# Two attention-and-routing edits: the value products of an attention in two parts, and one-hot rows compared in 16 bits

## The edit

In the first attention `attend` takes one key chunk instead of both, and the eight half products of a sample go one to each unit, between the unit's two score products: those of group 0 to u = 3 and 4, and so on, the last three in the next step. ScalarE's copies of the groups move to the start of the units 4, 6, 0 and 2. In the routing the four reductions that sum the one-hot rows become three additions of bf16 tensors over all samples, and the numbers that the lane and tile rows are compared with are cast once to 16 bits (`tile_no16`).

```diff
+        by_three = step_region.carve([C, B, 3, E], BF16)
+        by_two = step_region.carve([C, B, E], BF16)
...
+        tile_no16 = step_region.carve([128, LIST], F16)
...
-            def attend(b, r, g):
-                pe.wait_ge(exp_done, 8 * b + 2 * g + 2)
-                if not (is_first(b) and g == 0):
-                    pe.wait_ge(pv_copied, 4 * b + g)
-                for c in range(KC):
-                    for j in range(4):
-                        mm = pe.matmul(...)
-                mm.then_inc(pv_ready, 1)
+            def attend(b, r, g, c):
+                if c == 0:
+                    pe.wait_ge(exp_done, 8 * b + 2 * g + 2)
+                    if not (is_first(b) and g == 0):
+                        pe.wait_ge(pv_copied, 4 * b + g)
+                for j in range(4):
+                    mm = pe.matmul(...)
+                if c == KC - 1:
+                    mm.then_inc(pv_ready, 1)
...
                     if ahead:
                         score(b + 1, r + 1, 2 * u)
+                    if now and u >= 3:
+                        attend(b, r, (u - 3) // 2, (u - 3) % 2)
+                    if behind and u < 3:
+                        attend(b - 1, r - 1, (u + 5) // 2, (u + 5) % 2)
+                    if ahead:
                         score(b + 1, r + 1, 2 * u + 1)
...
                         keyed(b, r, u)
-                        if u in (3, 5, 7):
-                            attend(b, r, (u - 3) // 2)
...
-                        if u == 0:
-                            attend(b - 1, r - 1, 3)
...
ScalarE:
                 for u in range(8):
+                    if now and u in (4, 6):
+                        copy_group(b, (u - 4) // 2)
+                    if behind and u in (0, 2):
+                        copy_group(b - 1, 2 + u // 2)
                     if now and u == 0:
                         first_part(b, 1)
...
-                    if behind and u == 0:
-                        copy_group(b - 1, 3)
-                    if now and u in (3, 5, 7):
-                        copy_group(b, (u - 3) // 2)
...
VectorE, routing:
-                    taken = dve.tensor_reduce(taken_by[:, bs, :], one_hot[:, bs, :, :].rearrange("p b j e -> p b e j"), AX.X, ALU.add)
-            taken.then_inc(routed_to, 1)
+            dve.tensor_tensor(by_three[:, :, :, :], one_hot[:, :, 0:3, :], one_hot[:, :, 3:6, :], ALU.add).then_inc(routed, 1)
...
+            dve.tensor_tensor(by_two[:, :, :], by_three[:, :, 0, :], by_three[:, :, 1, :], ALU.add).then_inc(routed, 1)
...
+            dve.tensor_tensor(taken_by[:, :, :], by_two[:, :, :], by_three[:, :, 2, :], ALU.add).then_inc(routed_to, 1)
...
+            dve.tensor_copy(tile_no16[:, :], tile_no)
...
-                    dve.tensor_scalar(lane_hot[:, k, j, :], tile_no[:, 0:128], lane_f[:, bass.ds(b * TOP + j, 1)], None, ALU.is_equal)
-                    last = dve.tensor_scalar(tile_hot[:, k, j, :], tile_no, tile_f[:, bass.ds(b * TOP + j, 1)],
+                    dve.tensor_scalar(lane_hot[:, k, j, :], tile_no16[:, 0:128], lane_f[:, bass.ds(b * TOP + j, 1)], None, ALU.is_equal)
+                    last = dve.tensor_scalar(tile_hot[:, k, j, :], tile_no16[:, :], tile_f[:, bass.ds(b * TOP + j, 1)],
                                              token[:, bass.ds(b, 1)], ALU.is_equal, ALU.mult)
```

More of the change, by code:

```diff
@@ L251, in program @@
         picked = step_region.carve([C, 4, TOP, E])
+        step_region.taken = scratch
+        by_three = step_region.carve([C, B, 3, E], BF16)
+        by_two = step_region.carve([C, B, E], BF16)
         slot_of = more.rearrange("p b g h -> p b (g h)")
@@ L749, in keyed @@
                 mm.then_inc(st_ready, 1)
-            def attend(b, r, g):
-                pe.wait_ge(exp_done, 8 * b + 2 * g + 2)
-                if not (is_first(b) and g == 0):
-                    pe.wait_ge(pv_copied, 4 * b + g)
-                for c in range(KC):
-                    for j in range(4):
-                        mm = pe.matmul(ps[32 * j:32 * j + 32, PV, 0:T], v_b[:, r % RING, c, 4 * g + j, :],
-                                       probs[:, (2 * g + j // 2) % 4, j % 2, c, :], start=(c == 0), stop=(c == KC - 1))
-                mm.then_inc(pv_ready, 1)
+            def attend(b, r, g, c):
[4 more added lines that the diff above has]
+                for j in range(4):
+                    mm = pe.matmul(ps[32 * j:32 * j + 32, PV, 0:T], v_b[:, r % RING, c, 4 * g + j, :],
+                                   probs[:, (2 * g + j // 2) % 4, j % 2, c, :], start=(c == 0), stop=(c == KC - 1))
+                if c == KC - 1:
+                    mm.then_inc(pv_ready, 1)
             def turn_y(b, g):
@@ L808, in _ @@
             attention_steps(pe, step)
-            attend(B - 1, B - 1, 3)
+            for u in range(3):
+                attend(B - 1, B - 1, (u + 5) // 2, (u + 5) % 2)
             turn_y(B - 1, 2)
@@ L1180, in step @@
                         second_part(b + 1, 0)
-                    if behind and u == 0:
-                        copy_group(b - 1, 3)
-                    if now and u in (3, 5, 7):
-                        copy_group(b, (u - 3) // 2)
             attention_steps(act, step)
+            copy_group(B - 1, 2)
             copy_group(B - 1, 3)
@@ L1588, in _ @@
                                   chosen_f[:, bs, 0:TOP].unsqueeze(3).broadcast_to(shape), ALU.is_equal).then_inc(routed, 1)
-                dve.wait_ge(routed, 18 + n)
-                with nc.allow_low_precision("sums of zeros and ones"):
-                    taken = dve.tensor_reduce(taken_by[:, bs, :], one_hot[:, bs, :, :].rearrange("p b j e -> p b e j"), AX.X, ALU.add)
-            taken.then_inc(routed_to, 1)
-            done = 17 + B // QB
+            dve.wait_ge(routed, 17 + B // QB)
+            dve.tensor_tensor(by_three[:, :, :, :], one_hot[:, :, 0:3, :], one_hot[:, :, 3:6, :], ALU.add).then_inc(routed, 1)
+            dve.wait_ge(routed, 18 + B // QB)
+            dve.tensor_tensor(by_two[:, :, :], by_three[:, :, 0, :], by_three[:, :, 1, :], ALU.add).then_inc(routed, 1)
+            dve.wait_ge(routed, 19 + B // QB)
+            dve.tensor_tensor(taken_by[:, :, :], by_two[:, :, :], by_three[:, :, 2, :], ALU.add).then_inc(routed_to, 1)
+            done = 19 + B // QB
             dve.wait_ge(counted, 1)
```

## What the kernel has to compute

```python
# first attention, B=16, C=128, T=256, H=16, Dh=8
att = einsum('bhqd,bhkd->bhqk', Q, K) / sqrt(Dh) + b[0]
att = softmax(att * m + (1 - m) * -1e30)
y   = einsum('bhqk,bhkd->bhqd', att, V)

# routing, 2048 tokens, 64 experts, top 6
_, eidx = top_k(masked_scores, 6)
w = take_along_axis(scores, eidx, 1); w = w / w.sum(-1) * 2.5
h = relu2(einsum('th,ehi->tei', x2d, w1)) * route_w
routed = einsum('tei,eih->th', h, w2)
```

## The kernel as it stood

| | before |
|---|---|
| median of 3 runs | 1310.85 us |
| time of the profiled execution | 1298.76 us |
| its span in the trace | 1296.9 us |
| PE busy | 785.3 us (61%) |
| DVE busy | 706.8 us (54%) |
| ACT busy | 461.2 us (36%) |
| POOL busy | 385.9 us (30%) |
| mean granted TensorE clock | 0.823 |

### Its profile

The page is one execution under the profiler, slowest core; times in us unless marked ns, Lnnn a source line. Parts: engine busy times, 40 slices in busy tenths (PEclk is TensorE's granted clock), DMA queues, the critical chain, the costliest instruction groups (busy, mean ns, idle before and its releaser), DMA issues.

```text
span 1296.9 us, 20496 instructions
## 1 busy us (share of the span) xinstructions
PE 785.3 (61%) x5174; PEld 509.0 (39%) x5188; DVE 706.8 (54%) x1644; ACT 461.2 (36%) x1004; POOL 385.9 (30%) x394
## 2 busy tenths in 40 slices
PE   2438878888886157774777785023589999860000
PEld 1115444544442023431565564012377777650000
DVE  5266657766643434533556653979556665433433
ACT  2306656655661014442224231000166666540000
POOL 7510000000014401110111111000466766527775
PEclk8758999999998569996899999565699999885555
DMA  3765445444524578861122120000476766874443
GB/s 98 205 89 56 47 51 60 55 46 49 60 65 142 199 167 188 184 167 55 41 77 69 49 81 33 0 0 0 134 190 188 196 193 189 138 125 115 120 119 100
DMA packets 150361, 134.10 MB, mean 103 GB/s; under 512 B 57776, under 2 KB 136144, under 8 KB 149808
## 3 DMA queue, kind: packets, MB, share of 16 engines
q1 hardware_dynamic: 136544, 99.97, 33.5%
q0 software_dynamic: 12240, 33.44, 12.2%
q10 hardware_dynamic: 1536, 0.20, 0.1%
HBM read 92.95 MB, written 40.00 MB: 103 GB/s over the span
## 4 chain that ended last, share of the span: by engine, by line
issue 29%; PE 23%; DMA 14%; POOL 11%; DVE 11%; ACT 5%; SPq 4%; ACTq 1%; DVEq 0%; POOLq 0%
POOL step_region L1849 7%; PE ps L1098 5%; DMA y_rows<-step_region 5%; PE ps L1110 3%; DMA step_region<-step_region 3%; DMA weights_region<-in_x 3%; PE ps L1003 2%; PE ps L1104 2%; SPq L487 1%; ACT step_region L1223 1%; DVE step_region L1646 1%; DVE step_region L1645 1%; POOL weights_region L1755 1%; ACTq L1230 1%; PE ps L985 1%
## 5 line engine op out<-in xcount | busy, mean ns | idle before, releaser
L1827 POOL DMA_INDIRECT step_region<-x_d,step_region x159 | 151.2, 951 | 202.4 <-DVE step_region L1657 138.7
L1354 DVE TENSOR_REDUCE weights_region<-ps 128x2 f32<-128x512 f32 x256 | 163.0, 683 | 57.9 <-PE ps L706 57.3
L1157 ACT ACTIVATE weights_region<-ps 128x1024 f32<-128x1024 f32 x128 | 129.0, 1023 | 37.5 <-PE ps L746 36.1
L706 PE MATMUL ps<-weights_region 96*128 96x256 bf16 x512 | 92.8, 291 | 66.5 <-DMA weights_region<-in_x 51.5
L1098 PE MATMUL ps<-step_region 128*128 128x128 f32 x636 | 107.2, 293 | 26.8 <-ACT step_region L1304 9.1
L1098 PEld LDWEIGHTS ps<-step_region 128*128 128x128 f32 x636 | 91.9, 197 | 62.9 <-DVE step_region L1667 24.8
L1667 DVE COPY step_region<-ps 128x256 f32<-128x256 f32 x159 | 67.5, 424 | 88.8 <-PE ps L1104 86.8
L1849 POOL DMA_INDIRECT step_region<-y_rows,step_region x96 | 93.3, 972 | 41.8 <-issue 28.9
L1755 POOL TENSOR_TENSOR weights_region<-weights_region 8x256 bf16<-8x256 f32 x32 | 20.0, 626 | 286.8 <-ACT weights_region L1143 286.8
L1110 PE MATMUL ps<-weights_region,step_region 128*128 x318 | 101.5, 402 | 0.2 <-DVE step_region L1674 0.2
L1299 ACT ACTIVATE step_region<-weights_region 128x256 f32 x159 | 65.4, 412 | 97.9 <-DVE step_region L1637 75.3
(11 more groups left out here) (215 smaller groups left out, 1468.1 us busy)
## 6 DMA issues: line engine op xcount, KB each, us to landing
y_rows<-step_region SPq DMA_DIRECT2D x159, 128.0 KB
weights_region<-in_w SPq DMA_DIRECT2D x4, 2048.0 KB, 8.6
weights_region<-in_w SPq DMA_DIRECT2D x16, 512.0 KB, 3.8
step_region<-x_d SPq DMA_DIRECT2D x16, 256.0 KB, 3.6
step_region<-in_cond SPq DMA_DIRECT2D x16, 256.0 KB, 4.3
q_parts<-weights_region SPq DMA_DIRECT2D x24, 128.0 KB, 2.5
k_parts<-weights_region SPq DMA_DIRECT2D x24, 128.0 KB, 2.3
weights_region<-q_parts SPq DMA_DIRECT2D x16, 192.0 KB
```

The lines of the kernel that those rows point to most:

```text
L706: mm = pe.matmul(ps[:, SCORE + h % 2, c * T:(c + 1) * T], q_op[0:ROW_MAX, slot, h, c * 128:(c + 1) * 128], k_op[0:ROW_MAX, slot, h, :], st ...
L1157: act.activation(probs[:, u % 4, :, :, :].rearrange("p h c t -> p h (c t)"), ps[:, 2 + 2 * (u % 2):4 + 2 * (u % 2), :], ACT.Exp).then_inc( ...
L1354: dve.tensor_reduce(neg_max[:, r % RING, :, h], ps[:, h % 2, :].rearrange("p (c t) -> p c t", c=KC), AX.X, ALU.max, negate=True).then_inc( ...
L1827: pool.indirect_dma_start(x_rows[:, r % AHEAD, :], None, x2_d, bass.IndirectOffsetOnAxis(ap=tile_token[:, r % AHEAD:r % AHEAD + 1], axis=0 ...
```

## Timing with the edit

The kernel now needs 0.79% more time.

| | before | after |
|---|---|---|
| median | 1303.12 us (13 runs) | 1313.48 us (13 runs) |
| ratio to before | 1 | 1.0079, 95% interval 1.0046 to 1.0112 |
| span of the profiled execution | 1296.9 us | 1315.0 us |
| mean granted TensorE clock | 0.823 | 0.797 |

A forecast was written before the change was run, and what follows sets the result against it. The prediction took the operand-load loop to bound the first attention's steps and VectorE alone the routing. 12 us saved in the routing, less 1 us lost in the attention, gave 1300 us, range 1284 to 1312 us.

The forecast's parts named there:

- The loop as the limit: First attention: the 18.54 us step is closed by operand loads at both ends; shorter TensorE work only lengthens the load wait.
- The half product and the group copy ahead of the maxima: First attention: work put before the maxima's transpose and first part may lengthen the load loop by some 0.3 us.
- 1 us lost in the attention: First attention as a whole: likeliest 1 us lost, between 5 us gained and 6 us lost.
- The routing, 12 us saved: Routing, where VectorE is alone: additions and 16-bit compares together save 12 us, which leaves the time in full.
- "5 to 8": Routing: three additions in place of four reductions taking 10.9 us save 5 to 8 us.
- The 5.8 us that I gave the additions: Routing: additions of 3072, 1024 and 1024 elements take 5.8 us, less if 16-bit additions run faster.
- A pair of compares: Routing, 96 pairs: 16 bits save about 0.07 us a pair, 7 us in all, or nothing if they don't help.
- The way to slower that I named: Attention loop grows 1 us in each of 16 steps, routing saves only 5 us: 1322 us; slower by over 1%, chance 0.05.

## Looking back

### Why the prediction was wrong

I predicted 1300 us (1284 to 1312), which was 11 us less than the 1310.85 us from which I started, a median of three runs; thirteen runs gave 1303.12 us. The kernel became 10 us slower instead: ratio 1.0079 (1.0046 to 1.0112), 1313.48 us. The cause is the first attention. Each of its steps is a loop over the operand loads: the row maxima are transposed and split into three bf16 parts, the parts are stored, the loads are issued behind these stores on the same queue, and the next step starts when they land. The change delays the end of the split from 3.43 to 5.59 us after the step's start, and the period grows from 18.46 to 20.31 us, 24.1 us in 13 steps. That outweighs the 14.6 us which the routing gains.

- The loop as the limit: right. The prediction said that shorter TensorE work in a step would only lengthen the wait for the load. The waits doubled, 16.5 to 33.7 us in ten. With loads cut to one head of 16, the same order of work turned from 1.85 us lost to 1.94 us gained in each step (period 16.32 us with the old order, 14.38 us with the new one).
- The half product and the group copy ahead of the maxima "may lengthen the loop by some 0.3 us", with 1 us lost in the attention: this is the step that failed. The term was mis-sized: the period grew by 1.85 us, and the attention lost 24 us in its steps. The 0.3 us was worked out from no row, and over 13 steps it would already have been 4 us, not 1. Two things were missing.
- First, the clock. Before, a step began after a wait of some 1.8 us, and only in a few steps did the granted clock fall from full (2.4 GHz) to half (1.2 GHz). The interleaved step, whose own work is shorter, waits some 3.6 us, and in every step the clock is at half for its head, which is just the part of TensorE's work that lies on the loop: a half product takes 1.08 us where it takes 0.64 at full clock. The longer head makes the loop longer. With eight idle products put into the wait, steps that started at full clock had the split done after 4.09 us instead of 5.59, and the kernel took 1301.16 us, ratio 0.9993, with more work. That agrees in kind with the Trainium skill, "TensorE: Matmul & The Clock Gate", Part 1, by which the array goes back to half its clock when it idles. Counted so, 1.50 of the 2.16 us are clock; counted from steps at half clock in the old order, which needed 4.46 us, it is 1.03 us. Seven half-clock stretches of 3.4 us were left with the idle products, where the changed kernel has ten of 6.8 us, so that run's time does not give the clock's price in full.
- Second, the way of the delay. The other 0.66 us (1.12 us at half clock) is work: a half product now stands ahead of the transpose of the maxima, and the prediction counted this and a group copy. It did not follow ScalarE's order on: the second part of the maxima stands behind the first exponentials of the step, and these wait for the same half product. With the product moved behind the transpose alone nothing changed (third part after 5.58 us, ratio 1.0078). With the second part moved ahead of the exponentials as well it was done after 3.30 us (3.51 at half clock), the period 18.03 us and the ratio 0.9864. So the clock costs the loop some 0.2 us once this work is out of its way. In the kernel before the second part stood behind the exponentials too, so this last move gains something beyond undoing the loss.
- The loads themselves: not slower. From the last load's issue to the next step it is 9.0 us before and 8.8 us after.
- The routing, 12 us saved: right in its terms and a little low. The reductions of 10.9 us became additions of 3.1 us, 7.8 us of the "5 to 8" that I allowed. This agrees with the Trainium skill, "VectorE: DVE Perf Modes", the perf-mode tier table, where an addition of 16-bit tensors runs at twice the rate of 32-bit ones: 1759 ns for 3072 elements here, and 1757 ns for 1536 elements of a product written in fp32. The 5.8 us that I gave the additions follow from 1.14 ns an element, as in that product, and not from the 1.1 that I named (5.6 us); it changes nothing. A pair of compares costs 0.077 us less, as worked out from two compares of different length (0.07 us). With the routing part alone the kernel took 1287.71 us, ratio 0.9865 (0.9807 to 0.9923); the 14.6 us that the stretch shows would be 0.9888, within that interval.
- The way to slower that I named, 1 us longer in each step with only 5 us from the routing, had the right mechanism and too small a size: it was 1.85 us, with 14.6 us from the routing. I gave it 5%. The prediction has no term for the clock. Its two rows, score products of four matmuls in 0.65 and 0.61 us, are at or near full clock; the half clock shows one row further in the same step, where the transpose of the maxima takes 0.63 us against 0.38 at full clock.

Open are the 4.6 us more between the attention and the routing in the profiled execution; no run isolates them, and over the eight profiled executions this stretch differed by up to 9 us.

### What to carry to other kernels

Where a stage waits for a transfer at each step, find what issues the transfer, and follow the way from the step's start to that issue through every engine's own order. Only work ahead of the issue counts; interleaving that fills gaps elsewhere lengthens the wait, and anything that it puts ahead of the issue is lost time in each step. Look at the clock in the stretch right after the wait: a longer wait can make the head of the next step slower, and where that head leads to the next transfer, the step gets longer by saving time.

### What the runs showed of the hardware

- The granted clock fell once in each step of the loop. In the changed kernel between 130 and 330 us ten stretches of 6.8 us at half clock follow each other every 20.5 us, against four of 3.4 us before. The period of the step is 20.31 us. With the loads cut and no wait left there was no such stretch, under either order.
- Eight needless f32 products of 128x128 in a wait of some 3.6 us made the kernel about 11 us faster than without them (1301.16 us, ratio 0.9993, against 1.0079).
- Compares of one-hot rows with an fp32 scalar per partition: 349 ns to 306 ns for 168 elements and 269 to 236 ns for 128, when the input tensor went from f32 to f16, an eighth less. Most of such a compare does not grow with its length: 16 elements took 227 ns and 168 took 300 in the kernel before.
